# Graph layers: the last group of rows in parts of two, one and one tile, the last normalisation by scale and offset, and new orders

## The edit

The last group is split in three parts, of two tiles, one tile and one tile, where it was two halves. The last pair's matmuls from the third step on run first for its first tile and then for its second. For the two parts of one tile the joining of the sums is one instruction (the multiplier limited beforehand, `limit_dve`), ScalarE's exponential reads the sums and takes the division as its scale, and the other row steps are of one tile. In the last normalisation ScalarE takes `x = y * rstd + (-mean * rstd)`, the offset made by GpSimd, in place of VectorE's subtraction and ScalarE's multiplication; it now also covers the first two parts of the last group, and the last tile stays with VectorE. The orders on TensorE, VectorE, ScalarE and GpSimd are written anew over the last two attention layers. The rest of the orders, in the third layer and the first half of the fourth, is moved in the same manner and is not shown.

```diff
-        def norm_at(layer, g, half=None):
-            return layer * NG + g + (half or 0)
+        def norm_at(layer, g, part=None):
+            return layer * NG + g + (part or 0)
 
         def norm_by_act(i):
-            return i < FIRST_NORMS_BY_ACT or norm_at(2, 0) <= i < norm_at(3, NG - 1)
+            return norm_at(2, 0) <= i < norm_at(3, NG - 1, len(LAST_PARTS) - 1)
+
+        def by_offset(i):
+            return norm_at(3, 0) <= i and norm_by_act(i)
+
+        def offsets(i):
+            return sum(by_offset(m) for m in range(i + 1))
 
         def norms(i):
             return sum(norm_by_act(m) == norm_by_act(i) for m in range(i + 1))
...
 
-        def rows_of(g, half=None):
-            return tiles(g) if half is None else slice(g * GT + 2 * half, g * GT + 2 * half + 2)
-
-        def within(half=None):
-            return slice(0, GT) if half is None else slice(2 * half, 2 * half + 2)
-
-        def many(half=None):
-            return GT if half is None else 2
+        LAST_PARTS = ((0, 2), (2, 3), (3, 4))
+
+        def within(part=None):
+            return slice(0, GT) if part is None else slice(*LAST_PARTS[part])
+
+        def rows_of(g, part=None):
+            return slice(g * GT + within(part).start, g * GT + within(part).stop)
+
+        def many(part=None):
+            return within(part).stop - within(part).start
 
         def turn_at(al, g):
...
             sp.dma_start(x[:, :, :], x_in.rearrange("p (t f) -> p t f", f=F)).then_inc(x_loaded, 16)
-            for g, half in ((0, None), (1, None), (2, None), (3, 0), (3, 1)):
-                rows = rows_of(g, half)
-                wait_x(sp, norm_at(3, g, half))
+            for g, part in ((0, None), (1, None), (2, None), (3, 0), (3, 1), (3, 2)):
+                rows = rows_of(g, part)
+                wait_x(sp, norm_at(3, g, part))
                 sp.dma_start(out[:, rows.start * F:rows.stop * F],
                              x[:, rows, :].rearrange("p t f -> p (t f)")).then_inc(stored, 16)
-            sp.wait_ge(stored, 16 * (NG + 1))
+            sp.wait_ge(stored, 16 * (NG + len(LAST_PARTS) - 1))
...
-        def norm_pool(pool, layer, g, half=None):
-
-            i, b, qs = norm_at(layer, g, half), norm_at(layer, g) % 2, within(half)
+        def norm_pool(pool, layer, g, part=None):
+
+            i, b, qs = norm_at(layer, g, part), norm_at(layer, g) % 2, within(part)
             pool.wait_ge(mv_ready, i + 1)
             if norm_by_act(norm_at(layer, g) - 2):
                 pool.wait_ge(x_act_ready, norms(norm_at(layer, g) - 2))
             pool.tensor_scalar(v[:, b, 0, qs], mv[:, b, qs, 1], LN_EPS, None, ALU.add).then_inc(v_ready, 1)
             pool.wait_ge(v_ready, i + 1)
+            if by_offset(i):
+                pool.tensor_scalar(offset[:, b, qs], mv[:, b, qs, 0], -1.0, None, ALU.mult).then_inc(negated, 1)
             pool.tensor_tensor(rstd[:, b, 0, qs], v[:, b, 0, qs], powers[:, 0, qs], ALU.pow).then_inc(rstd_ready, 1)
+            if by_offset(i):
+                pool.wait_ge(negated, offsets(i))
+                pool.wait_ge(rstd_ready, i + 1)
+                pool.tensor_tensor(offset[:, b, qs], offset[:, b, qs], rstd[:, b, 0, qs], ALU.mult).then_inc(offset_ready, 1)
 
...
             masks_pool(pool, 1, 10, 11)
+            norm_pool(pool, 2, 0)
             masks_pool(pool, 1, 12, 13)
-            norm_pool(pool, 2, 0)
             masks_pool(pool, 1, 14, 15)
             norm_pool(pool, 2, 1)
             last_piece(pool, 2, 0)
+            norm_pool(pool, 2, 2)
             last_piece(pool, 2, 1)
-            norm_pool(pool, 2, 2)
             norm_pool(pool, 2, 3)
             masks_pool(pool, 2, 8, 9)
             masks_pool(pool, 2, 10, 11)
             masks_pool(pool, 2, 12, 13)
+            norm_pool(pool, 3, 0)
             masks_pool(pool, 2, 14, 15)
-            norm_pool(pool, 3, 0)
             norm_pool(pool, 3, 1)
             norm_pool(pool, 3, 2)
             norm_pool(pool, 3, 3, 0)
             norm_pool(pool, 3, 3, 1)
+            norm_pool(pool, 3, 3, 2)
 
 
         def turned_act(act, n, g):
...
                     act.activation(signs[:, gs, jt, :], r_row[:, gs, :], ACT.Sign,
                                    bias=sd[:, al, jt, 1:2]).then_inc(signs_ready, 1)
...
-        def normalize_act(act, layer, g):
-
-            i, b = norm_at(layer, g), norm_at(layer, g) % 2
-            act.wait_ge(centered_ready, i + 1)
-            act.wait_ge(rstd_ready, i + 1)
-            for q in range(GT):
-                last = act.activation(x[:, g * GT + q, :], h[:, b, q, :] if layer == 0 else y[:, g * GT + q, :], ACT.Copy, scale=rstd[:, b, 0, q:q + 1])
+        def normalize_act(act, layer, g, part=None):
+
+            i, b, qs = norm_at(layer, g, part), norm_at(layer, g) % 2, within(part)
+            if by_offset(i):
+                act.wait_ge(offset_ready, offsets(i))
+                for q in range(qs.start, qs.stop):
+                    last = act.activation(x[:, g * GT + q, :], y[:, g * GT + q, :], ACT.Identity, bias=offset[:, b, q:q + 1],
+                                          scale=rstd[:, b, 0, q:q + 1])
+            else:
+                act.wait_ge(centered_ready, i + 1)
+                act.wait_ge(rstd_ready, i + 1)
+                for q in range(GT):
+                    last = act.activation(x[:, g * GT + q, :], y[:, g * GT + q, :], ACT.Copy, scale=rstd[:, b, 0, q:q + 1])
             last.then_inc(x_act_ready, 1)
 
-        def exp_act(act, al, g, half=None):
-
-            k, qs = al * NG + g, within(half)
-            act.wait_ge(h_ready, k + (half or 0) + 1)
+        def exp_act(act, al, g, part=None):
+
+            k, qs = al * NG + g, within(part)
+            act.wait_ge(h_ready, k + (part or 0) + 1)
             act.activation(e[:, k % 2, qs], h[:, k % 2, qs], ACT.Exp).then_inc(e_ready, 1)
+
+        def tile_exp_act(act, part):
+
+            k, q, row = NL * NG - 1, within(part).start, rows_of(NG - 1, part).start
+            act.wait_ge(rinv_ready, k + part + 1)
+            act.activation(e[:, k % 2, q], sums[:, (NG - 1) % 2, q, 1, 0:F], ACT.Exp, scale=rinv[:, row:row + 1]).then_inc(e_ready, 1)
...
-            signs_act(act, 2, 7, 14)
+            signs_act(act, 2, 7, 12)
             exp_act(act, 2, 0)
-            signs_act(act, 2, 14, 16)
+            signs_act(act, 2, 12, 16)
+            normalize_act(act, 3, 0)
             exp_act(act, 2, 1)
-            normalize_act(act, 3, 0)
             normalize_act(act, 3, 1)
             exp_act(act, 2, 2)
             normalize_act(act, 3, 2)
             exp_act(act, 2, 3, 0)
-            exp_act(act, 2, 3, 1)
+            tile_exp_act(act, 1)
+            normalize_act(act, 3, 3, 0)
+            tile_exp_act(act, 2)
+            normalize_act(act, 3, 3, 1)
...
+        def tile_dve(dve, al, p, t):
+
+            n = al * PAIRS + p
+            dve.wait_ge(pair_done, n + 1 + t)
+            dve.tensor_reduce(sums[:, p // 2 % 2, 2 * (p % 2) + t], pair_sums(n)[:, t].rearrange("p m (k f) -> p m f k", k=PIECES),
+                              AX_X, ALU.add).then_inc(pair_read, 1)
+
+        def limit_dve(dve, rows):
+
+            dve.wait_ge(c0_ready, NL * NG)
+            dve.tensor_scalar(limited[:, :], c0[:, NL - 1, rows], HIGHEST, None, ALU.min).then_inc(limit_ready, 1)
+
+        def tile_rows_dve(dve, part):
+
+            k, q, row = NL * NG - 1, within(part).start, rows_of(NG - 1, part).start
+            n = k + part + 1
+            low, high = sums[:, (NG - 1) % 2, q, 0, :], sums[:, (NG - 1) % 2, q, 1, :]
+            dve.wait_ge(limit_ready, 1)
+            dve.wait_ge(pair_read, 2 * k + part + 1)
+            dve.scalar_tensor_tensor(out=high, in0=low, scalar=limited[:, q - 2:q - 1], in1=high, op0=ALU.mult,
+                                     op1=ALU.add).then_inc(total_ready, 1)
+            dve.wait_ge(total_ready, n)
+            dve.reciprocal(rinv[:, row:row + 1], high[:, F:F + 1]).then_inc(rinv_ready, 1)
+            dve.wait_ge(rinv_ready, n)
+            dve.tensor_scalar(h[:, k % 2, q], high[:, 0:F], rinv[:, row:row + 1], None, ALU.mult).then_inc(h_ready, 1)
...
             pair_dve(dve, 2, 2)
+            masks_dve(dve, 2, 9, 10)
             rows_dve(dve, 2, 0)
-            masks_dve(dve, 2, 9, 10)
+            second_dve(dve, 2, 9, 10)
             residual_dve(dve, 2, 0, 0)
-            second_dve(dve, 2, 9, 10)
-            masks_dve(dve, 2, 10, 12)
+            masks_dve(dve, 2, 10, 11)
+            residual_dve(dve, 2, 0, 1)
+            masks_dve(dve, 2, 11, 13)
+            statistics_dve(dve, 3, 0)
             second_dve(dve, 2, 11, 12)
-            masks_dve(dve, 2, 12, 14)
-            residual_dve(dve, 2, 0, 1)
+            masks_dve(dve, 2, 13, 14)
+            pair_dve(dve, 2, 3)
             second_dve(dve, 2, 13, 14)
-            pair_dve(dve, 2, 3)
             masks_dve(dve, 2, 14, 15)
-            statistics_dve(dve, 3, 0)
             rows_dve(dve, 2, 1)
```

(194 more changed lines are left out.)

53 lines of the change are left out of this document (28 added, 25 removed).

## What the kernel has to compute

```python
def attention_layer(x, adj, W, a, slope):      # layers 0, 2 (slope 0.2) and 3 (slope 0.01)
    h = x @ W
    e = leaky_relu((h @ a[:64])[:, None] + (h @ a[64:])[None, :], slope)
    p = softmax(where(adj > 0, e, very_negative), axis=1)
    return elu(p @ h)

x = layernorm(x + attention_layer(x, adj, W0, a0, 0.2))
x = layernorm(x + series_layer(x, adj, w_k, w_q))
x = layernorm(x + attention_layer(x, adj, W2, a2, 0.2))
x = layernorm(x + attention_layer(x, adj, W3, a3, 0.01))
```

## Where the time went without the edit

| | before |
|---|---|
| median of 3 runs | 360.03 us (359.98 to 360.18) |
| time of the profiled execution | 359.99 us |
| span of its profile | 357.8 us |
| TensorE busy | 340.2 us (95%) |
| VectorE busy | 277.7 us (78%) |
| ScalarE busy | 229.2 us (64%) |
| GpSimd busy | 84.5 us (24%) |
| mask matmuls of line 1669, all three attention layers | 141.3 us, 1536 instructions |
| signs of line 576 | 101.6 us, 96 instructions |
| store of 64 KB, from issue to landing | 1.7 us |

### Profiler output for the unedited kernel

How to read it: one execution, slowest core, us unless ns; L and a number is a source line. 1 busy time by engine, 2 the same in 40 slices (tenths; PEclk the granted TensorE clock), 3 DMA queues, 4 the chain that set the end, 5 groups by cost and what they waited for, 6 DMA issues and landing times.

```text
span 357.8 us, 9800 instructions
## 1 busy us (share of the span) xinstructions
PE 340.2 (95%) x4065; PEld 296.4 (83%) x4065; DVE 277.7 (78%) x677; ACT 229.2 (64%) x286; POOL 84.5 (24%) x106
## 2 busy tenths in 40 slices
PE   8899989989999999999999999999999999999991
PEld 5688989744446677689999999999999999899991
DVE  2997999898999999994533322358979979979995
ACT  3999996599999989760000000027999849899530
POOL 8415457462220000000000000122103433213332
PEclk9999999999999999999999999999999999999997
DMA  8999930000000000000000000000000000000000
GB/s 143 105 150 106 107 31 0 3 1 2 0 3 0 2 2 3 0 4 2 3 2 2 4 2 2 2 4 2 0 3 2 2 3 2 1 2 2 2 31 29
DMA packets 5835, 6.81 MB, mean 19 GB/s; under 512 B 416, under 2 KB 5280, under 8 KB 5792
## 3 DMA queue, kind: packets, MB, share of 16 engines
q0 software_dynamic: 4352, 4.20, 12.7%
q1 hardware_dynamic: 1296, 1.73, 1.5%
q10 hardware_dynamic: 144, 0.26, 0.2%
HBM read 18.24 MB, written 0.52 MB: 52 GB/s over the span
## 4 chain that ended last, share of the span: by engine, by line
PE 40%; DVE 23%; ACT 14%; DMA 9%; issue 7%; POOL 5%; POOLq 0%; ACTq 0%; DVEq 0%
PE psum L1893 23%; DMA adj<-adj_t 9%; ACT prob L576 8%; DVE prob L1028 5%; PE psum L1901 4%; PE psum L1902 4%; PE psum L1869 4%; PE psum L1669 3%; POOL adj L482 3%; DVE prob L1132 2%; DVE prob L1114 2%; DVE y L1171 2%; ACT prob L675 2%; DVE stats L874 1%; DVE prob L1149 1%
## 5 line engine op out<-in xcount | busy, mean ns | idle before, releaser
L1669 PE MATMUL psum<-prob 128*128 128x195 bf16 x1536 | 141.3, 249 | 4.2 <-DVE prob L1132 2.0
L1669 PEld LDWEIGHTS psum<-prob 128*128 128x128 fp8e4 x1536 | 134.4, 96 | 8.0 <-DVE prob L1132 3.2
L576 ACT ACTIVATE prob<-r_row,sd 128x1024 int8<-128x1024 f32 x96 | 101.6, 1141 | 0.2
L1893 PE MATMUL psum<-val,prob 128*128 128x128 f16 x1536 | 87.3, 218 | 0.0
L1893 PEld LDWEIGHTS psum<-val,prob 128*128 128x128 f16 x1536 | 86.6, 97 | 0.1
L528 ACT ACTIVATE xT<-psum 128x256 f32<-128x256 f32 x12 | 4.5, 377 | 81.0 <-PE psum L1567 76.0
L1901 PE MATMUL psum<-adj,hide 128*128 128x512 fp8e4 x128 | 48.6, 379 | 2.0 <-ACT r_row L662 1.4
L1902 PE MATMUL psum<-r_row 72*128 72x512 bf16 (+1 forms) x128 | 48.6, 380 | 0.0
L428 POOL TENSOR_SCALAR v<-mv 128x4 f32<-128x4 f32 (+1 forms) x13 | 5.5, 421 | 167.1 <-DVE mv L881 167.1
L932 DVE TENSOR_REDUCE e<-psum 128x256 f32<-128x512 f32 x12 | 8.3, 691 | 43.6 <-PE psum L1893 43.6
L1114 DVE TENSOR_TENSOR prob<-prob,adj 128x512 int32<-128x512 int32 x48 | 34.0, 713 | 7.9 <-ACT prob L576 4.7
(11 more groups left out here) (126 smaller groups left out, 367.2 us busy)
## 6 DMA issues: line engine op xcount, KB each, us to landing
adj<-adj_t POOLq DMA_DIRECT2D x16, 256.0 KB, 22.7
x<-x_rows SPq DMA_DIRECT2D x1, 512.0 KB, 8.1
out_rows<-x SPq DMA_DIRECT2D x3, 128.0 KB, 1.8
wts<-weights SPq DMA_DIRECT2D x1, 278.0 KB, 4.3
xT<-x_turned ACTq DMA_DIRECT2D x1, 256.0 KB, 3.3
xT<-x_turned SPq DMA_DIRECT2D x1, 256.0 KB, 3.5
wts<-weights SPq DMA_DIRECT2D x1, 131.0 KB, 3.1
out_rows<-x SPq DMA_DIRECT2D x2, 64.0 KB, 1.7
```

What stands on the lines that cost most here:

```text
L576: act.activation(signs[:, gs, jt, :], r_row[:, gs, :], ACT.Sign, bias=sd[:, al, jt, 1:2]).then_inc(signs_ready, 1)
L1669: last = pe.matmul(pair_sums(n)[:, t, m, :], mask[m][:, g, jt, i * PART:(i + 1) * PART], upper[al][:, jt, m].rearrange("p k f -> p (k f)") ...
L1893: last = pe.matmul(product_sums(k, q), prob16[:, g, jt, a, q * PART:(q + 1) * PART], val16[:, (n + 1) % 2, jt, 0:HALF], start=(q == 0 and ...
```

## Forecast, written ahead of the run

TensorE was taken to set the pace, with a serial tail behind its last matmuls. From 360.0 us, 1.0 for the tail and 0.6 for TensorE's idle time were subtracted, giving 358.4 us, range 357.0 to 360.1 us.

## Measured

The kernel needs nearly the same time, 0.22% less.

| | before | after |
|---|---|---|
| median of 12 runs each | 359.87 us (359.39 to 360.42) | 359.22 us (358.69 to 359.51) |
| time of the profiled execution | 359.99 us | 359.51 us |
| span of its profile | 357.8 us | 357.5 us |

The ratio is 0.9978, with a 95% interval of 0.9969 to 0.9986: the change makes the kernel 0.65 us faster. That is 0.22%, with 0.2% inside the interval, and less than half of the forecast 1.6 us. 358.4 us was forecast with a range of 357.0 to 360.1 us. The profile of the change is that of the slowest of its 12 executions, so differences of single profiles come out smaller than those of the medians.

A forecast was written before the change was run, and what follows sets the result against it.

The forecast's parts named there:

- forecast 1.6 us: Whole kernel: 1.0 us from a shorter tail and 0.6 us of TensorE's idle time, from 360.0 to 358.4 us.
- 1.0 us in the tail: Serial tail behind TensorE's last matmuls: net 1.0 us shorter, after the backlog on VectorE is set against 1.6 us saved.
- 0.6 us on TensorE: Before the last matmuls: new orders win 0.6 us of idle time, 1.4 us from 305 us on and a like amount earlier.
- TensorE sets the pace: Last two layers: TensorE bounds them, its last 320 mask matmuls run back to back for 28.34 us; no matmul is removed.
- the steps of the tail save 1.6 us: Tail with one tile, not two: reduce 0.41, write 0.24, multiply and add 0.33, four steps 0.20, statistics 0.3, GpSimd power 0.1.
- the statistics of the last pair's first tile: VectorE's tail: statistics of tile 0 now stand behind the reduce of tile 1, costing 0.3 us.
- The last reduce starts about 0.3 us behind TensorE's end: VectorE still works on tile 0 when TensorE stops, so tile 1's reduce starts about 0.3 us late.
- called the backlog small: VectorE at TensorE's end: earlier reads of pairs 5 and 6 and the removed subtractions keep its backlog small; no separate size.
- an exponential in ScalarE's queue as a danger: Part of the slower case: an exponential that ScalarE waits for between signs starves TensorE.
- earlier reads by VectorE: Ahead of the tail: earlier reads of pairs 5 and 6 help keep VectorE's backlog small; no separate size.
- The strongest way to a slower kernel: VectorE steps ahead of masks, or an exponential between signs, starve TensorE: 4 us of stalls, 363.0 us; slower's chance 0.12.

## Review

### Why the prediction was right in its direction and too large in its size

The whole, times as medians and the rest from one profile of each kernel. The kernel before took 359.87 us beside the change, 359.90 us beside four of the others and 359.74 us beside scale and offset alone. "Late" is the start of VectorE's last reduce behind TensorE's end, the last product is the one that writes the last rows, and "rest" is what lies behind it. "Wait" is the time that VectorE stood for the exponential of the last group's first part.

| kernel | time, us | wait | late | reduce to last product | rest |
|---|---|---|---|---|---|
| before | 359.87 | 0.25 | 0.13 | 5.26 | 2.09 |
| scale and offset alone | 359.83 | 1.43 | 0.71 | 5.26 | 2.16 |
| and the new orders | 359.35 | 1.19 | 0.04 | 5.06 | 2.13 |
| and the three parts (the change) | 359.22 | 1.20 | 1.33 | 3.92 | 1.94 |
| and the exponential ahead of group 2's writes | 357.94 | none | 0.24 | 3.92 | 1.92 |
| the change under the old orders | 359.90 | 1.43 | 2.35 | 3.93 | 1.90 |
| the change without scale and offset | 360.98 | 0.26 | 2.26 | 4.18 | 1.94 |

The main cause that the change gave 0.65 us and not the forecast 1.6: the parts shorten the way from the last reduce to the last product by 1.34 us, but 1.20 us of it are given back, since the last reduce starts that much later behind TensorE's end. VectorE stands 1.20 us for an exponential that lies on ScalarE behind four writes of an earlier group. With these two exchanged, and nothing else, the kernel took 357.94 us. The 0.65 us that remain come only with the new orders. They let VectorE read the last sums earlier: the last pair but one 23.45 us behind the start of the last 320 matmuls, where it was 24.35 in the kernel before and 24.29 with the change under the old orders. Without them the same parts and the same scale and offset gave nothing (359.90 us). Nor do these orders work with the subtractions put back at the places chosen for them (360.98 us).

The range held because it was wide and reached up to the kernel before. The forecast had two gains, 1.0 us in the tail and 0.6 us on TensorE, and both were too large.

- **TensorE sets the pace, and no matmul goes away: right.** The last 320 matmuls took 28.34 us before and 28.35 us after.
- **With one tile instead of two behind TensorE the steps of the tail save 1.6 us, and the statistics of the last pair's first tile, which now stand in between, cost 0.3: right.** 1.34 us were measured, 1.3 forecast; the reduce of one tile took 0.56 us where 0.55 was estimated.
- **The last reduce starts about 0.3 us behind TensorE's end: this step failed.** It was 1.33 us, of which 0.13 were there before. The prediction counted VectorE's own work and called the backlog small. That work does allow 0.24 us, as the exchanged queue showed. What ScalarE does ahead of the exponential was put at nothing, though the prediction named an exponential in ScalarE's queue as a danger, there only among the signs and for TensorE. So the tail gained 0.14 us up to the last product, and 0.15 us behind it that were not in the sum, instead of 1.0.
- **The new orders win 0.6 us of TensorE's idle time: this step failed.** From a fixed product of the second layer to the start of the last 320 matmuls it took 217.55 us where it was 217.60. The two idle stretches of 0.5 us in front of pairs' first matmuls and two short ones around the turned rows at 311 us are there in both kernels. One of 0.49 us at 302 us is gone, but two of 0.25 and 0.27 us near 284 and 287 us came in. The orders were worth 0.5 us (359.83 to 359.35, with two halves and with scale and offset in both) by another way that the prediction named only as a help: earlier reads by VectorE.
- **The strongest way to a slower kernel was that steps placed ahead of masks, or an exponential between signs, starve TensorE: it did not come.** With the subtraction and the plain scale put back it did, in part: TensorE waited 0.56 us for a read by VectorE.

It is scale and offset that made this wait, not the parts or the new orders. The kernel before has the same writes ahead of the same exponential, and VectorE stood 0.25 us there. With scale and offset alone added it stood 1.43 us, and in the change with the subtraction put back 0.26. The profiles give the growth from 0.25 to 1.20 us in three pieces, counted from the end of the statistics (start of the last step, 346.04 us before and 345.03 after). The writes start 2.40 us after it instead of 1.90, 0.50 us later, since GpSimd now has two more small steps in front of them. They take 0.37 us more. And the exponential's operand is ready 0.08 us sooner.

A single write takes 425 ns, not 332. The Trainium skill, "ScalarE: Activation LUTs", What ACT_TABLE_LOAD costs, says that each per-partition pointer operand adds about 93 ns to an activation; the trace agrees, 93 ns for the offset. And "Perfetto Trace Analysis", Tensor Engine Instruction, in the Trainium skill, calls the queues of ScalarE, VectorE and GpSimd strict FIFO; the exponential that started 1.20 us after its operand, and at once when it stood first, agrees.

Of the measured 0.65 us the two profiles show 0.33 behind the loads and the first layer (from a fixed product of the second layer to the end it was 253.42 us and is 253.09). About 0.2 us more lies outside the span that a profile covers. By the spans recorded for each execution, to 0.1 us, the device time was 2.13 to 2.22 us longer than the span in 20 executions of the kernel before, 2.12 to 2.24 in the kernel with only the new tiles declared, 1.85 to 2.17 in the change, and 1.77 to 1.85 in the two kernels with scale and offset and two halves. So scale and offset alone made the span 0.4 us longer (358.0 against 357.6 us by the medians) while the time stayed the same. The gain outside the span comes with the change's code and not with where the new tiles lie (ratio 0.9998). What stays open is what it is, since no profile shows it, and the last 0.1 us, which is less than the scatter: the fixed point itself moved between 103.79 and 104.67 us from profile to profile.

### What to carry to other kernels

Before work is split finer at the end, go through each engine's queue, not only the one that seems busy: an engine that is idle most of the time (ScalarE was busy 5.3 of the last 15.4 us before TensorE's end) can hold the chain up if a store's operand stands ahead of an operand of the chain. A change of an instruction in such a queue is to be priced with what stands behind it: the offset took the subtraction from VectorE, and made the writes start later and last longer in front of an exponential. Where two items of a queue become ready at nearly the same time, the one that the last chain waits for goes first. And an order that wins the pacing engine nothing can still be what makes another change pay, so parts of a change are to be tried together and one by one.

### What the runs showed of the hardware that was not expected

The writes of the last layer's rows in the kernel before, and then in the changed one, by line; the three numbers are the shortest, median and longest of them in ns:

```profile
L585 ACT ACTIVATE x<-y,rstd x12: 332/332/349, 339.2 to 348.7; 128x64 f32<-128x64 f32 x12
```

```profile
L604 ACT ACTIVATE x<-y,offset,rstd x15: 423/425/441, 335.1 to 354.1; 128x64 f32<-128x64 f32 x15
```

The offset per partition costs 93 ns for 64 columns, over a fifth of the instruction. The stores of the changed kernel, from issue to landing, in its page:

```profile
out_rows<-x SPq DMA_DIRECT2D x1, 64.0 KB, 1.7
out_rows<-x SPq DMA_DIRECT2D x2, 32.0 KB, 1.5
```

A store of half the bytes landed 0.2 us sooner after its issue; what lies behind the last product fell from 2.09 to 1.94 us.
